# Probabilities turned by DMA transpose instead of TensorE, with two homes in PSUM for the first half of the scores

### What is the reference?

```python
q = jnp.transpose(q * scale, (0, 2, 1, 3)); k = ...; v = ...
q = _fq_sym(q, axis=-1)                     # round(q / s) * s, s = max|q| / 127
k = _fq_sym(k, axis=-1)
v = _fq_sym(v, axis=2)
attn = jnp.einsum('bhqd,bhkd->bhqk', q, k)
attn = jax.nn.softmax(attn.astype(jnp.float32), axis=-1)
attn = _fq_unsigned(attn, axis=-1)          # round(a / s) * s, s = max(a) / 255
out = jnp.einsum('bhqk,bhkd->bhqd', attn, v)
```

### Which lines change?

The bytes of a unit are turned by one transposing DMA from SBUF to SBUF, issued by SyncE, two bytes at a time (16-bit items, eight blocks of 128 x 128 items). TensorE's transposes and the copies of the words by ACT and DVE are gone, with their two PSUM banks; the first half of the scores uses those in every second unit. The order of the values' rows and the widening follow the pairs of bytes. Widening, the product and the output come one unit later. SyncE's loop is written out, and the queries of the next tile are loaded in between.

```diff
@@ -28,6 +28,7 @@
 BF16 = mybir.dt.bfloat16
 U8 = mybir.dt.uint8
 U32 = mybir.dt.uint32
+U16 = mybir.dt.uint16
 ALU = mybir.AluOpType
 ACT = mybir.ActivationFunctionType
 AX = mybir.AxisListType
@@ -565,9 +566,9 @@
                 pe.wait_ge(q_evac, TPG * G - TPG)
                 for n in range(KB // NB):
                     for i in range(NB):
-                        w, j = (NB * n + i) // 4, (NB * n + i) % 4
+                        w, j = (NB * n + i) // 2, (NB * n + i) % 2
                         for c in range(KC):
-                            src = vq[:, c, 512 * w:512 * w + 512].rearrange("p (q j) -> p j q", j=4)[:, j, :]
+                            src = vq[:, c, 256 * w:256 * w + 256].rearrange("p (q j) -> p j q", j=2)[:, j, :]
                             last = pe.transpose(bank16(PAIR0 + n)[:, i * D + c * P:i * D + c * P + P], src,
                                                 identb[:, :])
                     last.then_inc(v_turned, 1)
@@ -1537,10 +1538,10 @@
         BODY = 2 * NH
         UNITS = T * NH
 
-        NS, NP, NB, NW, NV = 4, 4, 2, keep["words"].shape[1], 2
-
-        WORDS_LAG, VECTOR_WORDS_LAG, TURN_LAG, WIDEN_LAG, PV_LAG, OUT_LAG = 2, 5, 4, 4, 7, 9
-        SA, SB, WORD_BANK, O_BANK = 0, 2, 4, 6
+        NS, NP, NW, NV = 4, 4, keep["words"].shape[1], 2
+
+        WIDEN_LAG, PV_LAG, OUT_LAG = 5, 8, 10
+        SA, SB, O_BANK = (0, 4), 2, 6
         q_tile, sq_tile, q_in = keep["q_tile"], keep["sq_tile"], keep["q_in"]
         score = sb("score", [P, NS, ROWS])
         smax = sb("smax", [P, NS, 2])
@@ -1554,8 +1555,8 @@
         experts_in = sem("experts_in")
         sa_mm, sb_mm, max_a, max_b, bias_made, exp_made = map(
             sem, ("sa_mm", "sb_mm", "max_a", "max_b", "bias_made", "exp_made"))
-        turned, words_out_a, words_out_d, widened, pv_mm = map(
-            sem, ("turned", "words_out_a", "words_out_d", "widened", "pv_mm"))
+        widened, pv_mm = map(sem, ("widened", "pv_mm"))
+        turned = [sem(f"turned{n}") for n in range(NW)]
         rz_made, o_made = sem("rz_made"), sem("o_made")
         experts = Experts(nc, whole, sb, bank, both, keep, qT, score, o_all, out_rows)
         block = stack.enter_context(nc.Block())
@@ -1588,22 +1589,9 @@
             def head(self):
                 return self.k % NH
 
-        def by_vector(k):
-
-            return k % BODY % 5 == 4
-
-        def wait_words_out(eng, at):
-
-            mine = [k for k in range(BODY) if by_vector(k) == by_vector(at.k)]
-            before = sum(k <= at.k % BODY for k in mine)
-            eng.wait_ge(words_out_d if by_vector(at.k) else words_out_a,
-                        len(mine) * (at.i + at.k // BODY) + before)
-
-        def copy_words(eng, copy, at, done):
-            eng.wait_ge(turned, at.unit() + 1)
-            if at.at_least(NW):
-                eng.wait_ge(widened, at.unit() - NW + 1)
-            copy(words[:, at.k % NW, :], bank(WORD_BANK + at.k % NB).bitcast(U32)).then_inc(done, 1)
+        def wait_turned(eng, at):
+
+            eng.wait_ge(turned[at.k % NW], 16 * (BODY // NW * at.i + at.k // NW + 1))
 
         def steps(eng, lag, step, meanwhile=None):
 
@@ -1620,19 +1608,23 @@
 
         @block.sync
         def _(sp):
+            def turn(at):
+                sp.wait_ge(exp_made, at.unit() + 1)
+                if at.at_least(NW):
+                    sp.wait_ge(widened, at.unit() - NW + 1)
+                sp.dma_start_transpose(words[:, at.k % NW, :].bitcast(U16).rearrange("p (w q) -> p w q", q=P),
+                                       prob[:, at.k % NP, :].bitcast(U16)).then_inc(turned[at.k % NW], 16)
+
             sp.dma_start(keep["wp"][:, :, :], wp.rearrange("(c p) o -> p c o", p=P)).then_inc(experts_in, 16)
             for e in range(E):
                 sp.dma_start(keep["gu"][:, :, e, :], gu[e].rearrange("(c p) d -> p c d", p=P)
                              ).then_inc(experts_in, 16)
                 sp.dma_start(keep["dn"][:, e], dn[e].rearrange("(c p) d -> p c d", p=P)).then_inc(experts_in, 16)
-            with sp.Fori(1, T // 2) as i:
-                for slot in range(2):
-
-                    used = NH * (2 * i + slot - 1)
-                    sp.wait_ge(sb_mm, used)
-                    sp.wait_ge(bias_made, used)
-                    sp.wait_ge(exp_made, used)
-                    load_queries(sp, keep, qT, 2 * i + slot, slot)
+            for unit in range(UNITS):
+                at = At(unit // BODY, unit % BODY, True)
+                turn(at)
+                if at.head() == 0 and 0 < at.tile() < T - 1:
+                    load_queries(sp, keep, qT, at.tile() + 1, (at.tile() + 1) % 2)
             for slot in range(2):
                 sp.wait_ge(q_in[slot], 48 * T // 2)
             experts.sync(sp)
@@ -1642,7 +1634,7 @@
             def scores(at, half):
                 for n in range(2):
                     c = HALF * half + 512 * n
-                    last = pe.matmul(bank((SA, SB)[half] + n), q_tile[:, at.slot(), at.head() // 2, at.head() % 2, :],
+                    last = pe.matmul(bank((SA[at.k % 2], SB)[half] + n), q_tile[:, at.slot(), at.head() // 2, at.head() % 2, :],
                                      keep["kT"][:, at.head() // 2, c:c + 512], start=True, stop=True)
                 return last
 
@@ -1651,22 +1643,13 @@
                 if at.exists():
                     if at.head() == 0:
                         pe.wait_ge(q_in[at.slot()], 48 * at.i + 48)
-                    pe.wait_ge(max_a, at.unit())
+                    if at.at_least(2):
+                        pe.wait_ge(max_a, at.unit() - 1)
                     scores(at, 0).then_inc(sa_mm, 1)
                 v = at.before(1)
                 if v.exists():
                     pe.wait_ge(max_b, v.unit())
                     scores(v, 1).then_inc(sb_mm, 1)
-
-                v = at.before(TURN_LAG)
-                if v.exists():
-                    pe.wait_ge(exp_made, v.unit() + 1)
-                    if v.at_least(NB):
-                        wait_words_out(pe, v.before(NB))
-                    for n in range(4):
-                        last = pe.transpose(bank(WORD_BANK + v.k % NB)[:, n * P:n * P + P],
-                                            prob[:, v.k % NP, 512 * n:512 * n + 512].bitcast(F32), keep["ident"][:, :])
-                    last.then_inc(turned, 1)
                 v = at.before(PV_LAG)
                 if v.exists():
                     pe.wait_ge(widened, v.unit() + 1)
@@ -1700,7 +1683,7 @@
                     if at.at_least(NS):
                         dve.wait_ge(exp_made, at.unit() - NS + 1)
                     n = at.k % NS
-                    dve.tensor_scalar(score[:, n, 0:HALF], both(SA), 1.0, None, ALU.mult, ALU.max,
+                    dve.tensor_scalar(score[:, n, 0:HALF], both(SA[at.k % 2]), 1.0, None, ALU.mult, ALU.max,
                                       accum_out=smax[:, n, 0:1]).then_inc(max_a, 1)
                 v = at.before(1)
                 if v.exists():
@@ -1710,9 +1693,6 @@
                     n = v.k % NS
                     dve.tensor_scalar(score[:, n, HALF:ROWS], both(SB), 1.0, smax[:, n, 0:1], ALU.mult, ALU.max,
                                       accum_out=smax[:, n, 1:2]).then_inc(max_b, 1)
-                v = at.before(VECTOR_WORDS_LAG)
-                if v.exists() and by_vector(v.k):
-                    copy_words(dve, dve.tensor_copy, v, words_out_d)
                 v = at.before(OUT_LAG)
                 if v.exists() and v.head() == NH - 1:
 
@@ -1747,17 +1727,14 @@
                     n = at.k % NS
                     act.wait_ge(bias_made, at.unit() + 1)
                     if at.at_least(NP):
-                        act.wait_ge(turned, at.unit() - NP + 1)
+                        wait_turned(act, at.before(NP))
                     if at.head() == 0 and at.at_least(BODY):
                         act.wait_ge(rz_made, at.tile() - 1)
                     act.activation(prob[:, at.k % NP, :], score[:, n, :], ACT.Exp, bias=bias[:, n:n + 1],
                                    scale=sq_tile[:, at.slot(), 0, at.head():at.head() + 1],
                                    accum_out=z[:, at.slot(), at.head():at.head() + 1]).then_inc(exp_made, 1)
-                v = at.before(WORDS_LAG)
-                if v.exists() and not by_vector(v.k):
-                    copy_words(act, act.copy, v, words_out_a)
-
-            steps(act, WORDS_LAG, step)
+
+            steps(act, 0, step)
             experts.scalar(act)
 
         @block.gpsimd
@@ -1776,12 +1753,12 @@
                                        ALU.mult, ALU.add).then_inc(bias_made, 1)
                 v = at.before(WIDEN_LAG)
                 if v.exists():
-                    wait_words_out(pool, v)
+                    wait_turned(pool, v)
                     if v.at_least(NV):
                         pool.wait_ge(pv_mm, v.unit() - NV + 1)
                     pool.nop(nofuse=True)
```

(4 more changed lines are left out.)

### What did one profiled run look like?

The page is one execution under the profiler, slowest core; times in us unless marked ns, Lnnn a source line. Parts: engine busy times, 40 slices in busy tenths (PEclk is TensorE's granted clock), DMA queues, the critical chain, the costliest instruction groups (busy, mean ns, idle before and its releaser), DMA issues.

```text
span 1097.7 us, 24992 instructions
## 1 busy us (share of the span) xinstructions
PE 888.7 (81%) x8565; PEld 623.7 (57%) x8565; DVE 952.6 (87%) x1782; ACT 796.7 (73%) x1006; POOL 660.5 (60%) x653
## 2 busy tenths in 40 slices
PE   6999999999865777777777777776777776778898
PEld 5878787878643344444444444444444444445797
DVE  4779888988965999999998999997999998999343
ACT  2363445344432999999998999997999998999221
POOL 4323222322211688888887888886888887888300
PEclk9999999999976999999999999998999998998899
DMA  8000000000002100000000000000000000600000
GB/s 268 11 10 2 10 11 10 0 10 1 1 0 81 66 12 10 3 11 12 0 10 5 9 11 11 0 10 2 12 11 1 10 10 2 89 1 1 1 38 39
DMA packets 32866, 22.00 MB, mean 20 GB/s; under 512 B 20230, under 2 KB 30748, under 8 KB 32796
## 3 DMA queue, kind: packets, MB, share of 16 engines
q1 hardware_dynamic: 32592, 20.98, 7.1%
q10 hardware_dynamic: 204, 0.02, 0.0%
HBM read 12.34 MB, written 2.10 MB: 13 GB/s over the span
## 4 chain that ended last, share of the span: by engine, by line
DVE 30%; issue 21%; PE 8%; ACT 5%; POOL 2%; DVEq 1%; POOLq 0%; ACTq 0%
DVE s_score L1711 15%; DVE s_score L1703 11%; ACT s_prob L1753 4%; DVE v1T L1606 2%; PE ps L1645 2%; PE ps L1373 2%; POOL s_pT L1783 2%; PE ps L1332 1%; PE ps L1667 1%; ACT v1T L1606 1%; PE ps L1383 1%; PE ps L1677 1%; PE ps L1357 0%; DVE qT L1459 0%; DVE qT L1473 0%
## 5 line engine op out<-in xcount | busy, mean ns | idle before, releaser
L1753 ACT ACTIVATE s_prob<-s_score,s_bias,sq_tile 128x2048 uint8<-128x2048 f32 x256 | 536.6, 2098 | 20.1 <-POOL s_bias L1774 19.8
L1783 POOL TENSOR_SCALAR s_pT<-v1T 128x2048 bf16<-128x2048 uint8 x256 | 486.8, 1902 | 35.1 <-DVE v1T L1606 17.4
L1645 PE MATMUL ps<-kT,v1T 128*128 128x512 bf16 x1024 | 314.6, 391 | 155.0 <-DVE s_score L1711 113.9
L1703 DVE TENSOR_SCALAR_CACHE_REDUCE s_score<-ps 128x1024 f32<-128x1024 f32 x256 | 312.4, 1220 | 23.5 <-PE ps L1645 23.5
L1711 DVE TENSOR_SCALAR_CACHE_REDUCE s_score<-ps,s_smax 128x1024 f32<-128x1024 f32 x256 | 328.0, 1281 | 0.7 <-PE ps L1645 0.7
L1645 PEld LDWEIGHTS ps<-kT,v1T 128*128 128x128 bf16 x1024 | 61.5, 98 | 290.9 <-DVE s_score L1711 246.9
L1667 PEld LDWEIGHTS ps<-ident,s_prob 128*128 128x128 f32 x1024 | 127.5, 144 | 65.7 <-DVE v1T L1606 20.6
L1667 PE MATMUL ps<-ident,s_prob 128*128 128x128 f32 x1024 | 159.7, 279 | 0.4
L1677 PEld LDWEIGHTS ps<-w,s_pT 128*128 128x128 bf16 x4096 | 140.7, 96 | 5.8 <-POOL s_pT L1783 2.5
L1677 PE MATMUL ps<-w,s_pT 128*128 128x16 bf16 x4096 | 140.8, 170 | 2.0 <-POOL s_pT L1783 2.0
L1606 ACT COPY v1T<-ps 128x512 uint32<-128x512 uint32 x208 | 119.0, 572 | 10.8 <-PE ps L1667 10.8
(11 more groups left out here) (181 smaller groups left out, 1202.4 us busy)
## 6 DMA issues: line engine op xcount, KB each, us to landing
v1T<-qT SPq DMA_DIRECT2D x32, 128.0 KB, 2.7
ctx<-in_ctx SPq DMA_DIRECT2D x8, 256.0 KB, 2.8
qT<-in_L_ffn_w SPq DMA_DIRECT2D x2, 1024.0 KB, 6.8
gu<-in_L_ffn_gate_up_proj SPq DMA_DIRECT2D x4, 512.0 KB, 5.9
qT<-x_all SPq DMA_DIRECT2D x16, 128.0 KB, 5.4
out<-qT SPq DMA_DIRECT2D x4, 512.0 KB, 2.6
x_all<-in_x SPq DMA_DIRECT2D x1, 1792.0 KB, 12.3
dn<-in_L_ffn_down_proj SPq DMA_DIRECT2D x4, 256.0 KB, 6.8
```

The lines of the kernel that those rows point to most:

```text
L1645: last = pe.matmul(bank((SA, SB)[half] + n), q_tile[:, at.slot(), at.head() // 2, at.head() % 2, :], keep["kT"][:, at.head() // 2, c:c + 5 ...
L1703: dve.tensor_scalar(score[:, n, 0:HALF], both(SA), 1.0, None, ALU.mult, ALU.max, accum_out=smax[:, n, 0:1]).then_inc(max_a, 1)
L1753: act.activation(prob[:, at.k % NP, :], score[:, n, :], ACT.Exp, bias=bias[:, n:n + 1], scale=sq_tile[:, at.slot(), 0, at.head():at.head() ...
L1783: pool.tensor_scalar(pT[:, v.k % NV, :, :].rearrange("p (w j) q -> p w j q", j=4), words[:, v.k % NW, :].bitcast(U8).rearrange("p (w q j) ...
```

### How fast was the old version?

| | |
|---|---|
| Time, median of 3 runs (lowest, highest) | 1102.85 us (1099.79, 1103.03) |
| Span of the profiled execution | 1097.7 us |
| PE busy (share of the span) | 888.7 us (81%) |
| DVE busy | 952.6 us (87%) |
| ACT busy | 796.7 us (73%) |
| POOL busy | 660.5 us (60%) |
| DMA packets, volume | 32866, 22.00 MB |

### What did the forecast say?

The prediction took DVE's two maxima, tied with POOL, as the floor of 2.35 us a unit and expected 2.40: 1102.85 - 36 + 2 = 1069 us; forecast 1068 us, range 1045 to 1135.

### Faster or slower?

The edit saved 3.6% of the run time.

The changed kernel takes 1060.85 us (median of 4 runs, 1059.70 to 1063.57), the kernel before 1101.32 us beside it: ratio 0.9644, 95% interval 0.9621 to 0.9668, faster. The profiled spans are 1058.8 and 1097.7 us.

What follows compares the result with a forecast made beforehand.

Steps and rivals of the forecast that it cites:

- The main mechanism: Attention units: both copies of turned words leave DVE (0.13 us a unit) and ACT (0.46 us a unit).
- the size of the base: Attention before the change: 94.5 units in a 240 us stretch, 2.54 us each, 650 us for 256.
- the price of the transfer: DMA queue: 256 KB a unit at 269 GB/s, an estimated 1.0 us of 2.4, if turned transfers run like plain ones.
- Two tied engines: Attention: DVE and POOL both need 2.35 us a unit; some slack lost between them makes 2.40 us.
- 36 us were forecast: Attention's 256 units: 2.40 us expected, 0.14 us less a unit, 36 us in all.
- one more step of lag: End of attention: the added step drains there, 2 us back; 256 dispatches on the queue cost nothing while hidden.
- What the prediction feared most: Transposing DMA's issue or small pieces take 3.0 us a unit, all wait, 1220 us; slower overall given 0.28.
- the weaker rival: PE loses a third of its work, clock falls from 0.99 to half level, second-half scores late; slower overall 0.28.

### Why was the prediction right?

The prediction said that the copies of turned words would leave DVE and ACT, that the unit would fall from 2.54 to 2.40 us, that the DMA would stay hidden, and 1068 us in all. Measured: 1060.85 us against 1101.32, faster by 3.6%, within the range. The main mechanism was right; the size of the base, the reason for the last 0.05 us and the price of the transfer were not.

**Main cause: the copies.** In the kernel before, 208 units' copies of turned words were ACT's and 48 DVE's, and the two engines were loaded almost alike: DVE 2.35 us of maxima, 0.05 of output and 0.11 of copies, 2.51 a unit; ACT 2.09 of exponential and 0.47 of copy in four of five units, 2.47. On top of its load DVE waited 0.08 us a unit. Leaving out all copies and nothing else, with TensorE still turning the bytes and no second home, took the kernel from 1101.47 to 1053.44 us, more than the change itself gained. Leaving out DVE's alone gave 1074.46 us (beside 1099.27), with ACT busy 237.3 of 240 us; leaving out ACT's alone 1080.98, with DVE busy 237.8. The two single gains are 24.8 and 18.3 us, the one for both is 48.0. They come by different ways. Without its own copies DVE has 2.40 us of work, and ACT, right behind at 2.47, becomes the slowest. Without ACT's copies DVE's load stays at 2.51, and what goes is its waits: from 16.9 to 4.0 us between 360 and 960 us.

**The size was a little low.** 36 us were forecast in the loop, 43.8 came in the profiled runs (657.6 to 613.8 us from the first to the last first-half maximum). The base was the mis-sized term: 2.54 us a unit was read from one stretch, the whole loop ran at 2.58. In it DVE waited 19.4 us for scores, most of that behind three pauses of PE of 4.2 us each, two loop bodies apart, that no semaphore explains. No pause of more than 0.2 us is left in the changed kernel. They were also absent with all copies left out and with ACT's alone left out, by one profile each, so they go when ACT's copies go. How the one brings the other is not shown. The loads were a little off as well, as lengths of instructions were added that overlap with the next start: ACT came to 2.10 + 0.46 = 2.56 us, more than the 2.54 of the whole unit, and is 2.47 from start to start; DVE's copy came to 0.13 us a unit and is 0.11.

**Two tied engines: wrong.** The prediction put the 0.05 us between the floor of 2.35 (DVE's two maxima) and 2.40 down to slack between DVE and POOL, which it took to share the floor. It is DVE's own work: once a tile of 16 units the output takes 0.73 us (606.38 to 607.11 in the changed kernel), 0.046 a unit. DVE is busy 239.1 of 240 us, POOL 215.1; POOL's own work is 0.27 us of bias and 1.90 of widening, 2.17 a unit, and its spacing of 2.35 us was DVE's pace. That 2.40 came so near to the measured 2.41 is luck: the slack that was guessed had the size of the output that was left out.

**The end.** 2 us were forecast for one more step of lag that drains at the end; 3.6 came, and by the traces less from the drain itself than from the order of SyncE's program. The kernel before issued the first loads of the experts at 949.53 us, 60 us ahead of the last maxima; the changed one at 977.76, behind the last transposing transfer. The timelines around it, before and then changed (what ended the idle time stands in brackets):

```profile
949.53 1.30 SPq L1310 DMA_DIRECT2D qT<-x_all  x2
...
1021.57 1.23 DVE L1459 TENSOR_TENSOR qT<-ps,qT 128x1024 f32<-128x1024 f32 x1 [3.95 <-PE ps L1332]
```

```profile
967.03 10.64 SPq L1615 DMA_TRANSPOSE v1T<-s_prob  x5
...
977.76 7.71 SPq L1311 DMA_DIRECT2D qT<-x_all  x12
...
983.86 1.23 DVE L1460 TENSOR_TENSOR qT<-ps,qT 128x1024 f32<-128x1024 f32 x1 [9.25 <-DMA qT<-x_all]
```

DVE waits 9.25 us for the load where it waited 3.95 for PE. Two kernels with loops of 610.3 us say the same: with the transposing transfers (and one home, and TensorE's transposes put back) the part behind the loop took 92.1 us, with a wait of 9.26; without transfers and without copies it took 87.9, with a wait of 4.55. An earlier issue was not tried, so this part is read from the traces only.

**The transposing transfer was under-priced, without effect.** The prediction's estimate of 1.0 us a unit, from the 269 GB/s of the queue's plain transfers in the kernel before, stood against 1.44 us of the 16 engines (262,144 bytes, 182 GB/s while busy) and 1.23 us of issue on SyncE. Both fit under 2.41. By the page of the Trainium skill "Advanced Engine Details and Errata", section "X-Bar Transpose (TRN2)", transposing DMAs are as fast as regular ones, with 350 to 400 GB/s expected per core; this trace does not agree, with 182 against 269 GB/s. What the prediction feared most, a transfer that needs 3.0 us a unit and makes all wait, did not come, but it was near in one respect: with the same bytes turned a second time in two halves, SyncE had three issues of about 1.27 us a unit and the kernel took 1505.06 us. That is the limit of SyncE's issue, not of the 16 DMA engines, whose share of the time stayed at 0.68.

**The clock: the weaker rival happened, small.** The prediction named it: PE loses work, its granted clock falls, and scores reach DVE late. PE lost its transposes and its granted clock in attention fell from 0.99 to 0.87 on average, a mix of the full 2.4 GHz and half of it (0.50 from 600 to 603 us, 0.99 from 603 to 606). Two score matmuls then take up to 1.04 us instead of 0.60, and scores come some 0.07 us late for DVE, in one maximum of eight. Putting TensorE's transposes back, with nobody reading them, in the changed kernel with one home (the first half of the scores back in two PSUM banks) brought the clock to 1.00 and the time from 1063.27 to 1057.17 us, with a loop of 610.3 us instead of 615.0. The loop of the change itself was 613.8, so the clock cost it about 3.5 us; this is an inference, as two homes were not run at the full clock.

**The second home** of the first half of the scores did almost nothing: with one home the changed kernel took 1063.27 instead of 1060.85 us (the intervals of the ratios overlap), and at the full clock one home reached a loop of 610.3 us, 2.39 a unit, which is DVE's own work.

### What carries over to other kernels?

When several engines are nearly level, add up each one's own work per unit, small periodic pieces included; the new pace is near the largest of the sums that remain, and work must leave every engine that stands near it. Take the pace of before from the whole stage (first and last start of one line), as a window can miss pauses that come a few times only. Take an instruction's cost from one start to the next, as its length can overlap with its follower's. Work that moves to a DMA queue has a price on the issuing engine for each instruction, and loads that stand behind it in that program come late. Work taken from TensorE can lower its clock.

### What did the runs show of the hardware that was not expected?

- A DMA transpose from SBUF to SBUF took SyncE 1.23 us to issue for 128 x 1024 items of 16 bits, and 1.27 for half of them (the latter in the run with three issues a unit). The whole one landed after 3.0 us, with the 16 engines busy for 1.44 us of it.
- In the kernel before PE paused three times for 4.2 us, two loop bodies apart, with no wait that the profile shows. With nothing but ACT's copies left out there was none.
- Doing the same transposes on TensorE, unread, made a kernel 6.1 us faster (1063.27 to 1057.17), as the granted clock rose from 0.89 to 1.00.
- In the run with three issues a unit PE was busy for 133 of 240 us and its clock stood at 0.51 on average, nearly always the lower level:

```profile
460.00:700.00 240.00, 133.22 (x1149) 48.61 (x1146) 143.15 (x238) 127.15 (x117) 125.39 (x116) 0.51 0.68 130
```
